# Rebuilt timetable, and expert outputs added into two arrays of one row a token by the scattering DMA, in place of six parts a token folded on VectorE

## The chip, the core and the metric

One core of one Trainium2 chip. The metric is the time of one execution on the device in microseconds, as the median of a few runs. The profile is that of one further execution, taken by the hardware profiler. Engine names: PE is the matrix engine (TensorE), DVE is VectorE, ACT is ScalarE, POOL is GpSimd, SP is SyncE, which here does nothing but issue DMAs.

## The reference, cut to what matters

One transformer layer in fp32 with a mixture of experts. 4 batches of 1024 tokens, width 256.

```
x = x + layernorm(attention(layernorm(x)))     # 16 heads of 128, causal, 4 batches
x = x + layernorm(moe(layernorm(x)))           # 16 experts, width 176, top 6 by softmax

h      = tokens x 256
scores = softmax(h @ gate_w.T);  w, idx = top_k(scores, 6)
y      = sum over a token's 6 experts e of  w_e * ((silu(h @ w_gate[e].T) * (h @ w_up[e].T)) @ w_down[e].T)
```

## The kernel before, in words

Every large product is made as three matmuls in fp32r on the high and the low part of both operands (names ending in h and l), so each operand is split once by ACT (high part) and DVE or POOL (rest).

**Attention block** (`attention`). 64 heads, four at a time, called a quad. A quad has 32 steps (`p = j * 8 + s`), and lists written out by hand set what each engine does in each. Between the steps of one batch lies the routing of the batch before. Routing works on units of two tiles of 128 tokens, four units a batch. A unit takes three turns on PE (`TURNS`): transposes, gate product, and as third turn (`k = 2`) the count of how many tokens ahead of each token chose each expert. DVE does some 40 small steps (`ROUTE_AT`), and `slotf` is the last: the row that each of a token's six copies takes in `sorted`, an HBM array of 224 pages of 128 rows, each page of one expert. SP spreads the normalised rows into `copies` (six copies a token, L157), POOL writes the expert number, the token's row and the weight behind each copy, and scatters them with 12 indirect DMAs a unit (`SENDS_AT`, L185, "sends"). SP works through one list (`body`): output, value and key weights for the heads ahead, the blanks of `sorted` in the first batch, `unit_store` (first residual to `out`, L149), `spread_rows`, `unit_load` (`rows`, L141, and `res`, L145, for the next unit). At a batch boundary SP stores `acc` to `projected` (L691), waits until it has landed (`acc_out`), loads the bias rows into `acc` (L695) and the next `x` (L680), and then the next weights.

**Expert block** (`experts`). A loop over slots, `SLOTS = range(-4, 225)`. In slot t PE transposes the hidden activations of page t (`bank_h`, L1642) and the inputs of page t+3 (`bank_x`, L1650), multiplies gate and up of page t+2 (`ps_gu`, L1661) and down of page t-1 (`bank_y`, L1673). ACT scales that into `y` (four buffers), and POOL scatters `y` of page t-1 to `parts` (L1392), an HBM array with six rows a token, one for each chosen expert. SP loads page t+6 (`xs`, L1319, and its three words a row, `tags`, L1321). In slots -4 to 11 the weights of an expert are loaded and split, one expert a slot.

The last four units are routed inside this loop, at slots counted from `UNIT`: SP's `unit_store` at 16, `spread_rows` at 33 and 40, `unit_load` at 41, and POOL's sends at 35 to 40 and 42 to 53. SP takes all these and the page loads in one order. From slot 63 on, pairs of tiles are finished as `PAIR = 68 + 12 g` says: SP loads a tile's six parts (`parts_load`, 768 KB, L1333 to L1337), DVE folds them (`sums`: three adds of 128x256 of rows 3 to 5 on rows 0 to 2, two more adds L1493 and L1497, then the statistics), DVE takes the root, ACT applies the layernorm (L1462), POOL adds the pair to `out` in HBM with an accumulating DMA (L1407). The last eight tiles are done behind the loop (`late`): eight loads of 768 KB (L1373), per tile an add of 128x768, two of 128x256 and a statistics step (`tail_sum`, L1586 to L1592), and per pair root, shift, ACT and an accumulating DMA (L1411).

Of the kernel before, what the change touches and what calls it, by code (L numbers as in the profile page):

```python
# [5 lines left out]
ALU = mybir.AluOpType  # L6
# [14 lines left out]
QT = 8  # L21
ROOT = 0x5f3759df
# [12 lines left out]
class Route:  # L35
# [8 lines left out]
    TAIL = ("top", "idx", "hit0", "hit1", "chosen", "rsum", "weight", "later", "over0", "over1", "place", "need", "before", "more",  # L44
            "start", "base", "taken", "shift", "room", "laters", "overs", "placed", "here", "picked", "slotf")
    NEAR = HEAD + TAIL
    FAR = sum(((name,) if name[:4] != "mean" else (name, "var" + name[4:], "bits" + name[4:], "guess" + name[4:]) + tuple(r + name[4:] for r in
              ("square_0_", "times_0_", "better_0_", "square_1_", "times_1_", "better_1_", "square_2_", "times_2_", "better_2_")) for name in HEAD), ()) + TAIL

    def __init__(self, nc, ctx, consts, x_d, acc_d, x1_d, xs_d, mark_d):  # L50
# [12 lines left out]
        self.upper = sb("upper", [P, P])  # L63
        self.ones = sb("ones", [P, P])
# [4 lines left out]
        self.dest = sb("dest", [P, TG, TOPK])  # L69
# [3 lines left out]
        self.xf = self.copies[:].rearrange("p k d -> p (k d)")[:, 0:2 * D].rearrange("p (c n) -> p c n", c=self.C)  # L73
# [14 lines left out]
        self.chosen = sb("chosen", [P, TG, E])  # L88
# [19 lines left out]
        self.rows_in = sem("rows_in")  # L108
        self.x1_out = sem("x1_out")
# [10 lines left out]
    def after(self, u, name):  # L120

        if u < self.near:
            return u * len(self.NEAR) + self.NEAR.index(name) + 1
        return self.near * len(self.NEAR) + (u - self.near) * len(self.FAR) + self.FAR.index(name) + 1

# [5 lines left out]
    def constants(self, sp):  # L131
        c = self.consts
        for dst, src in ((self.upper, c["upper"]), (self.ones, c["ones"]), (self.prior, c["prior"]), (self.gate, c["gate"]),
                         (self.eid, c["eid"]), (self.first, c["first"]), (self.dest, c["dest"])):
            sp.dma_start(dst[:], src).then_inc(self.const_in, DMA)

    def unit_load(self, sp, u, src=None):

        if u:
            sp.wait_ge(self.spread, u * TG * DMA)  # L140
        sp.dma_start(self.rows[:], self.acc_d[u // self.units][:, self.tiles_of(u)] if src is None else src).then_inc(self.rows_in, DMA)  # L141
        if u:
            sp.wait_ge(self.x1_out, u * DMA)
            sp.wait_ge(self.step, self.after(u - 1, "stats2b"))
        sp.dma_start(self.res[:], self.x_d[u // self.units][:, self.tiles_of(u)]).then_inc(self.rows_in, DMA)  # L145
# [5 lines left out]
    def spread_rows(self, sp, u, t):  # L151
# [4 lines left out]
        src = self.rows[:, t].unsqueeze(1).to_broadcast([P, TOPK, self.D])  # L156
# [6 lines left out]
    def pool_slots(self, pool, u):  # L163

        pool.wait_ge(self.step, self.after(u, "slotf"))
        pool.tensor_copy(self.slot[:], self.slotf[:]).then_inc(self.packed, 1)

    def pool_words(self, pool, u, t):
# [4 lines left out]
        pool.tensor_copy(copies[:, :, self.D].bitcast(I32), self.dest[:, t])  # L173
# [3 lines left out]
    def pool_send(self, pool, u, n):  # L177

        if u == 0 and n == 0:
            pool.wait_ge(self.blank_in, 8 * DMA)  # L180
# [6 lines left out]
    def pool_move(self, pool, u):  # L187

        pool.wait_ge(self.packed, u * 3 + 3)
        by = -TG * P * TOPK if (u + 1) % self.units else (2 * self.tiles - TG) * P * TOPK  # L190
# [3 lines left out]
    def act_root(self, act, u, k):  # L194

        act.wait_ge(self.step, self.after(u, f"mean{k}"))
        if u == 0 and k == 1:
            act.wait_ge(self.ready, 1)
# [4 lines left out]
    def act_apply(self, act, u, k):  # L203

        act.wait_ge(self.step, self.after(u, f"shift{k}"))
        src = self.rows if k == 1 else self.res
        for t in range(TG):
            act.activation(self.rows[:, t], src[:, t], ACT.Identity, bias=self.nb[:, t:t + 1], scale=self.rstd[:, t:t + 1]).then_inc(self.applied, 1)
# [12 lines left out]
    def evict(self, act, k, u, ps):  # L221

        if k == 0:
            act.wait_ge(self.sent, (u * 12 + 1) * DMA)
# [19 lines left out]
    def turn(self, pe, k, u, ps, ident):  # L244

        E = self.E
        if k == 0:
            pe.wait_ge(self.applied, u * 4 + 4)
            for c in range(self.C):
                for t in range(TG):  # L250
                    last = pe.transpose(ps[:, (c * TG + t) * P:(c * TG + t + 1) * P], self.rows[:, t, c * P:(c + 1) * P], ident[:])
# [5 lines left out]
        else:  # L257
            pe.wait_ge(self.step, self.after(u, "chosen"))
            for t in range(TG):
                p = ps[:, t * E:(t + 1) * E]  # L260
                pe.matmul(p, self.upper[:], self.chosen[:, t], start=True, stop=False)
                if t:
                    pe.matmul(p, self.ones[:], self.chosen[:, 0], start=False, stop=False)
                pe.matmul(p, ident[:], self.count[:], start=False, stop=True)
            p = ps[:, TG * E:(TG + 1) * E]
            pe.matmul(p, self.ones[:], self.chosen[:, 0], start=True, stop=False)
            pe.matmul(p, self.ones[:], self.chosen[:, 1], start=False, stop=False)
            last = pe.matmul(p, ident[:], self.count[:], start=False, stop=True)
# [5 lines left out]
    def vector_start(self, dve):  # L274
# [3 lines left out]
        dve.memset(self.eps[:], EPS)  # L278
        dve.wait_ge(self.const_in, 7 * DMA)
        dve.tensor_copy(self.here[:], self.first[:]).then_inc(self.ready, 1)  # L280

    def restart(self, dve, u, page):
# [3 lines left out]
        dve.memset(self.count[:], 0.0)  # L286
        dve.memset(self.room[:], float(P))
        dve.tensor_scalar(self.here[:], self.first[:], float(page * P), None, ALU.add).then_inc(self.ready, 1)

    def vector(self, dve, name, u):  # L290

        E = self.E
        rows, res, mv, lg, top, idx, hit, chosen = self.rows, self.res, self.mv, self.lg, self.top, self.idx, self.hit, self.chosen
        var, half, rstd = self.var[:], self.half[:], self.rstd[:]
# [6 lines left out]
        if name == "stats1a":  # L301
            dve.wait_ge(self.rows_in, (u + 1) * 2 * DMA)
# [12 lines left out]
        elif name[:5] == "shift" and k in "12":  # L315
            if u < self.near:
# [22 lines left out]
        elif name == "res":  # L339
            dve.wait_ge(self.applied, u * 4 + 2)  # L340
            last = dve.tensor_tensor(res[:], res[:], rows[:], ALU.add)
# [12 lines left out]
        elif name == "chosen":  # L354
            dve.wait_ge(self.step, self.after(u, "hit1"))
            last = dve.tensor_reduce(chosen[:], hit[:].rearrange("p t k e -> p t e k"), AX.X, ALU.add)
# [55 lines left out]
def attention(nc, route, x_d, wqk_d, wv_d, bqkv_d, wo_d, bo_d, ident_d, mask_d, acc_d, blank_d):  # L412
# [26 lines left out]
    def plain(j):  # L439
        v0, v1 = ((V, j % 2 * 2 + n) for n in range(2))  # L440
        if j % 2 == 0:
# [20 lines left out]
                (10, 3): ("hit1",), (11, 1): ("chosen",), (11, 4): ("rsum",), (12, 1): ("weight",), (13, 1): ("later",), (13, 3): ("over0",),  # L462
# [13 lines left out]
    with ExitStack() as ctx:  # L476
# [7 lines left out]
        ident = sb("ident", [P, P])  # L484
        mask = sb("mask", [P, T])
        bias = sb("bias", [P, 3, heads])
        x = sb("x", [P, tiles, D])
# [7 lines left out]
        w_raw = sb("w_raw", [P, 2, 2, C, DH])  # L495
        w = [sb(f"w{z}", [P, 2, 2, C, DH], F32R) for z in "hl"]
        wv_raw = sb("wv_raw", [P, 2, C, 2 * DH])
# [16 lines left out]
        acc = sb("acc", [P, tiles, D])  # L514

# [10 lines left out]
        acc_out = sem("acc_out")  # L526
# [110 lines left out]
        def _(sp):  # L637
# [10 lines left out]
            blanks = blank_d.shape[0] // (2 * quads)  # L648

            def body(n, i, after, b):  # L650
# [3 lines left out]
                for h in range(2):  # L654
                    if b is None:
                        rows = slice((i * 2 + h) * blanks, (i * 2 + h + 1) * blanks)
                        sp.dma_start(route.xs_d[rows], blank_d[rows]).then_inc(route.blank_in, DMA)
                    sp.wait_ge(wo_ok, n * 2 + h + 1)
                    sp.dma_start(wo_raw[:], wo_d[i * 2 + h]).then_inc(wo_in, DMA)
                    if after is not END:  # L660
                        sp.wait_ge(wv_ok, n * 2 + h + 1)
                        sp.dma_start(wv_raw[:, h], wv_d[(i * 2 + 2 if after is PLAIN else 0) + h]).then_inc(wv_in[h], DMA)
                    for j in range(2):
                        if j == 1 and b is not None:
                            if h == 0:
                                route.unit_store(sp, u)
# [1086 lines left out]
```

## Time and profile before

| | |
|---|---|
| median of 3 runs | 2681.54 us (2679.02 to 2684.69) |
| profiled execution, its own time | 2681.78 us |
| span of the profile | 2679.6 us |
| PE / DVE / ACT / POOL busy | 2460.7 / 1805.2 / 1489.2 / 1135.4 us |
| attention block / expert block | about 0 to 2014 us / 2014 to 2680 us |

The span is the time from the first to the last instruction of the profiled execution, and 2.2 us of its own time lie around it. "PEclk" is the clock that PE was granted, as a share of full speed (1.00 is the upper of its two levels, 0.50 the lower).

### The profile page before, as it was taken

How to read it: one execution, taken by the hardware profiler on the slowest of the kernel's cores; microseconds unless marked ns; L12 is line 12 of the kernel's file. 1: busy time of each engine (PE TensorE's matmuls, PEld its weight loads, DVE VectorE, ACT ScalarE, POOL GpSimd, SP SyncE). 2: the span in 40 equal slices, each digit the busy share in tenths (PEclk: the TensorE clock that was granted, in tenths of full speed). 3: DMA queues.
4: the chain of work that ended last, by engine and by line, in shares of the span. 5: the costliest groups of instructions: out<-in, count | busy, mean ns of one | idle time of the engine just before them, and what ended most of it. 6: DMA issues, size and time to landing. Idle time of an engine off the chain costs nothing. (4 is left out here: it accounts for less than half of the span.)

```text
span 2679.6 us, 50402 instructions
## 1 busy us (share of the span) xinstructions
PE 2460.7 (92%) x17152; PEld 2289.0 (85%) x17152; DVE 1805.2 (67%) x5056; ACT 1489.2 (56%) x3691; POOL 1135.4 (42%) x1417
## 2 busy tenths in 40 slices
PE   7999999999999999999999999999986987978894
PEld 6999998888889888989898888889885987878894
DVE  6766677677767776777778777677667545655565
ACT  4555555556555555555555555555554654655563
POOL 3333333234445343535353534444345444445343
PEclk9999999999999999999999999999997998999997
DMA  6232220111111112111111211111117446666565
GB/s 215 72 104 100 72 72 17 68 35 58 52 62 60 38 37 99 60 33 60 33 60 36 87 35 58 39 54 60 48 35 216 127 135 192 175 190 188 158 176 156
DMA packets 165253, 239.36 MB, mean 89 GB/s; under 512 B 48768, under 2 KB 125968, under 8 KB 164496
## 3 DMA queue, kind: packets, MB, share of 16 engines
q1 hardware_dynamic: 140656, 177.09, 21.4%
q0 software_dynamic: 24352, 59.05, 6.9%
q8 instruction: 148, 2.42, 0.4%
q14 instruction: 97, 0.79, 0.1%
HBM read 143.49 MB, written 96.07 MB: 89 GB/s over the span
## 5 line engine op out<-in xcount | busy, mean ns | idle before, releaser
L723 POOL TENSOR_SCALAR prob<-prob,rtotal 128x1024 f32<-128x1024 f32 (+7 forms) x512 | 385.5, 753 | 1090.1 <-DVE rtotal L921 1088.1
L970 DVE TENSOR_TENSOR pTl<-ps_t,pTh 128x512 fp32r<-128x512 f32 (+3 forms) x768 | 410.1, 552 | 153.0 <-ACT pTh L848 150.4
L794 ACT ACTIVATE prob<-ps_s,least 128x1024 f32<-128x1024 f32 (+7 forms) x512 | 377.7, 738 | 143.1 <-DVE least L916 141.9
L848 ACT ACTIVATE pTh<-ps_t 128x512 fp32r<-128x512 f32 (+3 forms) x768 | 348.2, 489 | 88.2 <-PE ps_t L1109 87.9
L916 DVE CUSTOM_DVE_ANT_0 ps_s<-ps_s,mask 128x1024 f32<-128x1024 f32 (+7 forms) x512 | 386.9, 756 | 8.6 <-PE ps_s L1060 8.2
L1109 PE MATMUL ps_t<-ident,prob 128*128 128x128 f32 x2304 | 346.5, 277 | 41.7 <-POOL prob L723 16.8
L1072 PE MATMUL ps_w<-pTh,vh 128*128 128x256 f32 (+1 forms) x1280 | 355.8, 278 | 13.8 <-DVE pTl L970 10.6
L1072 PE MATMUL ps_w<-pTh,vl 128*128 128x256 f32 (+1 forms) x1280 | 361.0, 282 | 0.0
L1072 PE MATMUL ps_w<-pTl,vh 128*128 128x256 f32 (+1 forms) x1280 | 359.8, 281 | 0.0
L1392 POOL DMA_INDIRECT parts<-y,tags x224 | 220.9, 986 | 265.3 <-ACT y L1450 246.5
L1109 PEld LDWEIGHTS ps_t<-ident,prob 128*128 128x128 f32 x2304 | 263.5, 142 | 78.5 <-POOL prob L723 36.1
L1060 PE MATMUL ps_s<-kTh,qTh 128*128 128x512 f32 (+5 forms) x768 | 296.6, 386 | 0.0
L803 ACT ACTIVATE aTh<-ps_w,bias 128x256 fp32r<-128x256 f32 x256 | 121.0, 473 | 275.7 <-PE ps_w L1072 274.4
L1072 PEld LDWEIGHTS ps_w<-pTh,vh 128*128 128x128 f32 x1280 | 242.4, 189 | 34.2 <-DVE pTl L970 20.4
L1060 PE MATMUL ps_s<-kTl,qTh 128*128 128x512 f32 (+5 forms) x768 | 263.1, 343 | 0.0
L1060 PE MATMUL ps_s<-kTh,qTl 128*128 128x512 f32 (+5 forms) x768 | 262.8, 342 | 0.0
L1072 PEld LDWEIGHTS ps_w<-pTl,vh 128*128 128x128 f32 x1280 | 242.9, 190 | 4.1
L1072 PEld LDWEIGHTS ps_w<-pTh,vl 128*128 128x128 f32 x1280 | 242.8, 190 | 0.0
L185 POOL DMA_INDIRECT sorted<-copies,slot x192 | 193.6, 1009 | 72.2 <-issue 40.6
L1545 DVE TENSOR_TENSOR hTl<-bank_h,hTh 128x256 fp32r<-128x256 f32 x224 | 94.7, 423 | 169.5 <-ACT hTh L1430 167.4
L926 DVE SCALAR_TENSOR_TENSOR aTl<-ps_w,bias,aTh 128x256 fp32r<-128x256 f32 x256 | 123.5, 482 | 90.1 <-ACT aTh L803 90.1
L1049 PE MATMUL ps_w<-xTh,wh 128*128 128x512 f32 x512 | 164.9, 403 | 1.7 <-DVE xTl L896 1.5
(216 smaller groups left out, 6117.3 us busy)
## 6 DMA issues: line engine op xcount, KB each, us to landing
sorted<-in_blank SPq DMA_DIRECT2D x8, 3626.0 KB, 13.8
xs<-sorted SPq DMA_DIRECT2D x224, 128.0 KB
copies<-rows SPq DMA_DIRECT2D x32, 768.0 KB, 4.6
shared<-parts SPq DMA_DIRECT2D x24, 768.0 KB, 5.3
w_raw<-in_wqk SPq DMA_DIRECT2D x64, 256.0 KB, 4.6
wv_raw<-in_wv SPq DMA_DIRECT2D x32, 256.0 KB, 4.7
wo_raw<-in_wo SPq DMA_DIRECT2D x32, 256.0 KB, 5.0
late<-parts SPq DMA_DIRECT2D x8, 768.0 KB, 9.0
```

What stands on the lines that cost most here:

```text
L185: pool.indirect_dma_start(self.xs_d, at, self.copies[:, n % 6], None).then_inc(self.sent, DMA)
L723: pool.tensor_scalar(e, e, rtotal[:, r % 4:r % 4 + 1], 1.0, ALU.mult, ALU.mult).then_inc(prob_ok, 1)
L794: act.activation(probs(r, nb * n).rearrange("p (b n) -> p b n", b=nb), ps_s[:, r % 2, 0:nb, 0:n], ACT.Exp, bias=least[:, r % 4:r % 4 + 1], ...
L848: act.activation(turned(0, s, 4 * n, nb)[:, :, half * P:(half + 1) * P], src, ACT.Copy).then_inc(tr_hi, 1)
L916: dve.tensor_tensor_reduce(sc, sc, mask[:, T - nb * n:].rearrange("p (b n) -> p b n", b=nb), 1.0, HUGE, ALU.add, ALU.min, least[:, r % 4:r ...
L926: dve.scalar_tensor_tensor(out=lo, in0=ps_w[:, at.bank(PV, g), 0:2 * P], scalar=bias[:, V, bass.ds(at.hb, 1)], in1=hi.bitcast(F32), op0=AL ...
L970: dve.tensor_tensor(lo, src, hi.bitcast(F32), ALU.subtract).then_inc(tr_lo, 1)
L1049: last = pe.matmul(ps, w[a][:, j, which, c], xT[z][:, c, part * BANK:(part + 1) * BANK], start=(k == 0 and c == 0), stop=(k == 2 and c == ...
L1060: last = pe.matmul(ps_s[:, r % 2, c, 0:n], qT[a][:, j, qs], kT[z][:, j, c * n:(c + 1) * n], start=(k == 0), stop=(k == 2))
L1072: last = pe.matmul(ps[:, q0:2 * P], v[a][:, kt, at.j], turned(z, 2 * n, kt, 1)[:, 0, q0:2 * P], start=(kt == 0 and k == 0), stop=(kt == 2 ...
L1109: last = pe.transpose(ps_t[:, u % 2, i * P:(i + 1) * P], probs(s, (QT - s) * P)[:, kt * P:(kt + 1) * P], ident[:])
L1392: pool.indirect_dma_start(y6_d, at, y[:, n % 4], None).then_inc(y_out[n % 4], DMA)
```

## The change

Parts of it, by place:

1. **Expert outputs.** `parts` goes. Two arrays `sums0` and `sums1` of one row a token (and 128 rows for padding) take its place, blanked by two loads in the first batch. Page n is scattered into `sums[n % 2]` by an indirect DMA that adds. Ahead of it POOL waits until page n-2, the one before on the same array, has landed. DVE adds the two arrays of a pair of tiles (one add of 128x512) in place of ten adds, and SP loads 256 KB per array and pair in place of 768 KB per tile.
2. **Timetable of the experts.** Units every 34 slots instead of 36; store at 20 instead of 16, spreads at 31 and 45, sends at 34 to 39 and 43 to 53; `unit_load` is split into `rows_load` at 30, which waits for the step `top`, and `res_load` at 49. `copies` is spread from `res`, where the second layernorm is now applied in place. Pairs begin six slots later, with the load two slots ahead.
3. **Third routing turn.** Two small DVE steps (`sofar0`, `sofar1`) keep a running count, and three fp32r matmuls take the place of eight in fp32.
4. **SP in attention.** Weight loads ahead of store and spreads; at a batch boundary the next weights ahead of `acc` and `x`, and no wait there for the stored `acc`.
5. **Between the blocks.** The first three experts' weights are loaded at the end of attention, one DMA an expert (zero padded) instead of three, and the first four routing steps of the first expert unit (`MID`) are done there. `ident` is kept, `shared` and `acc` are used by both blocks.

```diff
-        UNIT = [-2 + 36 * n for n in range(units)]
+        UNIT = [-2 + 34 * n for n in range(units)]
-        SPREAD_AT = (33, 40)
-        WORDS_AT = (34, 41)
+        SPREAD_AT = (31, 45)
+        WORDS_AT = (32, 42)
-        PAIR = [68 + 12 * g for g in range(12)]
+        PAIR = [74 + 12 * g for g in range(12)]
...
                     pool.wait_ge(y_ok, n + 1)
+                    if n >= SUMS:
+                        pool.wait_ge(y_out[(n - SUMS) % 4], ((n - SUMS) // 4 + 1) * DMA)
                     at = bass.IndirectOffsetOnAxis(ap=tags[:, n % 16, 0:1].bitcast(U32), axis=0)
-                    pool.indirect_dma_start(y6_d, at, y[:, n % 4], None).then_inc(y_out[n % 4], DMA)
+                    pool.indirect_dma_start(sums_d[n % SUMS], at, y[:, n % 4], None, compute_op=ALU.add).then_inc(y_out[n % 4], DMA)
...
-            pe.wait_ge(self.step, self.after(u, "chosen"))
-            for t in range(TG):
-                p = ps[:, t * E:(t + 1) * E]
-                pe.matmul(p, self.upper[:], self.chosen[:, t], start=True, stop=False)
-                if t:
-                    pe.matmul(p, self.ones[:], self.chosen[:, 0], start=False, stop=False)
-                pe.matmul(p, ident[:], self.count[:], start=False, stop=True)
...
+            pe.wait_ge(self.step, self.after(u, "sofar1"))
+            n = TG * E
+            sofar = self.sofar[:].rearrange("p t e -> p (t e)")
+            pe.matmul(ps[:, 0:n + E], self.lower[:], sofar, start=True, stop=False)
+            pe.matmul(ps[:, 0:n], self.upper[:], sofar[:, E:n + E], start=False, stop=False)
+            last = pe.matmul(ps[:, n:n + E], self.upper[:], sofar[:, n:n + E], start=False, stop=True)
...
-                a = late[h // 2][:, h % 2 * 2 + j]
-                dve.wait_ge(late_in[c], DMA)
-                half = a[:, 0:3].rearrange("p k d -> p (k d)")
-                dve.tensor_tensor(half, half, a[:, 3:6].rearrange("p k d -> p (k d)"), ALU.add).then_inc(t_sum, 1)
...
+                a = late[h // 2][:, :, h % 2 * 2:h % 2 * 2 + 2]
+                dve.wait_ge(late_in[h], SUMS * DMA)
+                for k in range(1, SUMS):
...
+                    dve.tensor_tensor(a[:, 0], a[:, 0], a[:, k], ALU.add).then_inc(t_sum, 1)
...
+                if last is END:
...
+                    for e in range(3):
+                        sp.dma_start(shared[:, e * both_d.shape[2]:(e + 1) * both_d.shape[2]], both_d[e]).then_inc(weights_in[e], DMA)
```

How the rows of three engines read before and after. The line numbers of the two kernels differ.

PE in an attention quad, the third routing turn. `upper`, `lower` and `ones` are constant triangles and ones, `chosen` and `sofar` are the marks of the chosen experts and their running count. Before:

```order
L261 MATMUL ps_t<-chosen,upper 128x16
L264 MATMUL ps_t<-count,ident 128x16
L261 MATMUL ps_t<-chosen,upper 128x16
L263 MATMUL ps_t<-chosen,ones 128x16
L264 MATMUL ps_t<-count,ident 128x16
L266 MATMUL ps_t<-chosen,ones 128x16
L267 MATMUL ps_t<-chosen,ones 128x16
L268 MATMUL ps_t<-count,ident 128x16
L1109 MATMUL ps_t<-ident,prob 128x128 x3
```

And after:

```order
L1136 MATMUL ps_w<-pTl,vh 128x128
L1136 MATMUL ps_w<-pTh,vl 128x128
L280 MATMUL ps_t<-sofar,lower 128x48
L281 MATMUL ps_t<-sofar,upper 128x32
L282 MATMUL ps_t<-sofar,upper 128x16
L1173 MATMUL ps_t<-ident,prob 128x128 x3
```

The turn keeps its place, with three matmuls in place of eight.

SP at the boundary of batches 0 and 1. `acc<-in_bo` restarts the accumulator, `x` is the next batch's input, `wo_raw`, `wv_raw` and `w_raw` are the next weights. Before:

```order
L141 DMA rows<-acc 128x512 [waits work_lo]
L145 DMA res<-in_attn_query 128x2x256
L691 DMA projected<-acc 128x1536 [waits work_lo]
L695 DMA acc<-in_bo 128x8x256 [waits rows_in,acc_out]
L680 DMA x<-in_attn_query 128x8x256 [waits tr]
L659 DMA wo_raw<-in_wo 128x512 [waits wo_ok]
L662 DMA wv_raw<-in_wv 128x512 [waits wv_ok]
L672 DMA w_raw<-in_wqk 128x512 [waits w_ok]
L149 DMA out<-res 128x2x256 [waits r_step]
```

And after, where `x`, `w_raw` and `wv_raw` are parts of `shared`:

```order
L163 DMA res<-in_attn_query 128x2x256
L157 DMA rows<-acc 128x512 [waits work_lo]
L756 DMA projected<-acc 128x1536 [waits work_lo]
L690 DMA wo_raw<-in_wo 128x512 [waits wo_ok]
L695 DMA shared<-in_wv 128x512 [waits wv_ok]
L701 DMA shared<-in_wqk 128x512 [waits w_ok] x2
L695 DMA shared<-in_wv 128x512 [waits wv_ok]
L167 DMA out<-res 128x2x256 [waits r_step]
L701 DMA shared<-in_wqk 128x512 [waits w_ok]
L690 DMA wo_raw<-in_wo 128x512 [waits wo_ok]
L677 DMA acc<-in_bo 128x8x256 [waits rows_in,acc_out]
L682 DMA shared<-in_attn_query 128x8x256 [waits tr]
```

The weights moved ahead of the wait for `acc_out` and of the two large loads.

SP in the first expert unit, from the second spread on. `copies<-rows` and `copies<-res` are that spread, which waits for the sends of the first tile, `rows` and `res` are the loads for the next unit, and each `xs` and `tags` are a page. Before:

```order
L157 DMA copies<-rows 128x6x256 [waits sent]
L1319 DMA xs<-sorted 128x256 [waits y_out1,x_t]
L1321 DMA tags<-sorted 128x3
L141 DMA rows<-projected 128x512 [waits spread]
L145 DMA res<-in_attn_query 128x2x256 [waits r_step,x1_out]
L1319 DMA xs<-sorted 128x256 [waits y_out2,x_t]
L1321 DMA tags<-sorted 128x3
```

And after:

```order
L175 DMA copies<-res 128x6x256 [waits sent]
L1373 DMA xs<-sorted 128x256 [waits y_out2,x_t]
L1375 DMA tags<-sorted 128x3
L1373 DMA xs<-sorted 128x256 [waits y_out3,x_t]
L1375 DMA tags<-sorted 128x3
L1373 DMA acc<-sorted 128x256 [waits y_out0,x_t]
L1375 DMA tags<-sorted 128x3
L1373 DMA acc<-sorted 128x256 [waits y_out1,x_t]
L1375 DMA tags<-sorted 128x3
L163 DMA res<-in_attn_query 128x2x256 [waits spread]
```

The spread itself moved from slot 40 of the unit, in which the sixth send was issued, to slot 45, five slots behind it. `rows` moved ahead of both spreads, and `res` four slots behind.

POOL among the sends of a second tile: `parts` and `sums` are the scatters of a page, `sorted<-copies` a send. Before:

```order
L1392 DMA parts<-y,tags 53248x256 [waits y_ok] x2
L185 DMA sorted<-copies,slot 28672x259
L1392 DMA parts<-y,tags 53248x256 [waits y_ok] x2
L185 DMA sorted<-copies,slot 28672x259
L1392 DMA parts<-y,tags 53248x256 [waits y_ok] x2
```

And after, where `acc` holds `y`:

```order
L1445 DMA sums<-acc,tags 4224x256 [waits y_out1,y_ok]
L204 DMA sorted<-copies,slot 28672x259
L1445 DMA sums<-acc,tags 4224x256 [waits y_out2,y_ok]
L1445 DMA sums<-acc,tags 4224x256 [waits y_out3,y_ok]
L204 DMA sorted<-copies,slot 28672x259
```

Each scatter has a wait of its own now, with the sends queued behind it.

## Rows read from the trace of the kernel before

**Rows 1.** Stages: start:end, length, busy time of PE, PEld, DVE, ACT, POOL, PEclk, DMA.

```profile
508.00:2014.00 1506.00, 1443.46 (x10093) 1328.99 (x10092) 1076.05 (x2867) 851.55 (x2042) 644.03 (x853) 0.99 0.17 54
2073.00:2642.00 569.00, 499.30 (x3488) 479.67 (x3487) 313.23 (x1209) 323.70 (x931) 276.83 (x304) 0.94 0.56 163
```

**Rows 2.** PE in order of time, a third routing turn: start, length, instruction.

```profile
563.49 0.34 PE L261 MATMUL ps_t<-chosen,upper 128*128 128x16 f32 x2
...
565.24 0.52 PE L1109 MATMUL ps_t<-ident,prob 128*128 128x128 f32 x3
```

**Rows 3.** POOL and PE at two batch boundaries; the wait ahead stands in brackets.

```profile
526.79 0.40 POOL L707 TENSOR_SCALAR w_raw<-w_raw 128x256 f32<-128x256 f32 x1 [5.51 <-DMA w_raw<-in_wqk]
...
529.97 1.12 PE L1109 MATMUL ps_t<-ident,prob 128*128 128x128 f32 x4 [4.24 <-POOL prob L723]
...
1035.63 1.12 PE L1109 MATMUL ps_t<-ident,prob 128*128 128x128 f32 x4 [3.17 <-POOL prob L723]
```

**Rows 4.** The stretches behind these two waits, columns as in rows 1.

```profile
530.00:533.40 3.40, 3.40 (x19) 3.40 (x20) 1.23 (x5) 0.60 (x1) 2.92 (x4) 0.60 0.00 0
...
1035.60:1042.40 6.80, 6.77 (x36) 6.78 (x37) 1.97 (x8) 2.29 (x7) 3.63 (x6) 0.58 0.01 2
```

**Rows 5.** SP and PE between the two blocks, in order of time.

```profile
2015.10 0.33 SPq L691 DMA_DIRECT2D projected<-acc  x1
...
2020.95 0.42 SPq L1319 DMA_DIRECT2D xs<-sorted  x1
...
2036.86 0.69 PE L1642 MATMUL bank_h<-e_ident,hid 128*128 128x128 f32 x2 [4.50 <-DVE hid L1564]
```

**Rows 6.** Waits of PE, 2073 to 2642: us in total, times, longest.

```profile
PE bank_x L1650 <- DMA tags<-sorted: 40.1, 9, 6.8
PE bank_h L1642 <- DVE hTl L1545: 17.9, 19, 3.3
PE bank_h L1642 <- DVE owner L1578: 4.9, 1, 4.9
```

**Rows 7.** Waits of SP's queue, 2073 to 2642, same columns.

```profile
SPq L157 <- DMA sorted<-copies,slot: 71.8, 4, 18.1
SPq L1337 <- DVE shared L1497: 61.1, 12, 8.4
SPq L1333 <- DMA parts<-y,tags: 38.8, 3, 21.8
```

**Rows 8.** A stall of PE and what followed, columns as in rows 1.

```profile
2498.00:2505.80 7.80, 1.00 (x7) 0.73 (x6) 0.64 (x2) 0.75 (x2) 1.49 (x2) 0.77 0.97 262
2505.80:2509.20 3.40, 3.40 (x16) 3.35 (x15) 1.10 (x3) 0.94 (x3) 0.00 (x0) 0.52 0.95 300
```

**Rows 9.** PE, first instruction of two neighbouring undisturbed slots.

```profile
2486.48 0.38 PE L1642 MATMUL bank_h<-e_ident,hid 128*128 128x128 f32 x2
...
2488.60 0.38 PE L1642 MATMUL bank_h<-e_ident,hid 128*128 128x128 f32 x2
```

**Rows 10.** Chain that ended last: the last scatter, from POOL's start to landing.

```profile
2643.49 2.40 DMA parts<-y,tags
```

**Rows 11.** The stretch in which that scatter's data moved, columns as in rows 1.

```profile
2645.00:2645.60 0.60, 0.00 (x0) 0.00 (x0) 0.00 (x0) 0.00 (x0) 0.00 (x0) 0.99 0.61 219
```

**Rows 12.** POOL's last accumulating DMA, 256 rows of 1 KB.

```profile
2671.54 1.20 POOL L1411 DMA_DIRECT2D out<-late  x1 [1.92 <-ACT late L1472]
```

**Rows 13.** The stretch in which its data moved, columns as in rows 1.

```profile
2673.00:2676.00 3.00, 0.00 (x0) 0.00 (x0) 0.00 (x0) 0.00 (x0) 0.00 (x0) 0.50 0.72 87
```

**Rows 14.** DVE in the tail, in order of time.

```profile
2650.05 0.96 DVE L1586 TENSOR_TENSOR late<-late 128x768 f32<-128x768 f32 x1 [9.29 <-DMA late<-parts]
...
2651.97 0.43 DVE L1592 BATCH_NORM_STATS2 c_stats<-late 128x6 f32<-128x256 f32 x1
...
2654.66 0.25 DVE L1610 BATCH_NORM_AGGREGATE c_mv<-c_stats 128x2 f32<-128x6 f32 x2
...
2669.95 0.16 DVE L1599 SCALAR_TENSOR_TENSOR c_bias<-c_mv,c_rstd 128x2 f32<-128x2 f32 x1 [0.60 <-ACT c_rstd L1468]
```

More of the change, by code:

```diff
@@ L21 @@
 QT = 8
+SUMS = 2
 ROOT = 0x5f3759df
@@ L648, in _, with restart, rows_ahead, body @@
             blanks = blank_d.shape[0] // (2 * quads)
-            def body(n, i, after, b):
+            def restart(b):
+                sp.wait_ge(route.acc_out, DMA * b)
+                sp.wait_ge(route.rows_in, ((b - 1) * quads + 1) * DMA)
+                sp.dma_start(acc[:], bo_d.unsqueeze(1).to_broadcast([P, tiles, D])).then_inc(acc_in, DMA)
+            def rows_ahead(b, before):
+                sp.wait_ge(tr, b * (heads * UH + ULN) + ULN + (0 if before is None else before * quads * len(TURNS)))
+                sp.dma_start(x[:], x_d[b + 1]).then_inc(x_in, DMA)
+            def body(n, i, after, b, late):
                 u = n - quads
[L654 to L657, printed above, removed]
+                def out_load(h):
                     sp.wait_ge(wo_ok, n * 2 + h + 1)
                     sp.dma_start(wo_raw[:], wo_d[i * 2 + h]).then_inc(wo_in, DMA)
+                def value_load(h):
                     if after is not END:
@@ L672, in body, with blanks_out @@
                         sp.dma_start(w_raw[:, j], wqk_d[ahead]).then_inc(w_in[j], DMA)
[L673 to L684 removed]
+                def blanks_out(h):
+                    if b is None:
+                        if i and h == 0 and i <= SUMS:
+                            sums = sums_d[i - 1]
+                            sp.dma_start(sums, blank_d[0:sums.shape[0], 0:D]).then_inc(route.blank_in, DMA)
+                        rows = slice((i * 2 + h) * blanks, (i * 2 + h + 1) * blanks)
+                        sp.dma_start(route.xs_d[rows], blank_d[rows]).then_inc(route.blank_in, DMA)
@@ new lines, in body, with batch, late @@
+                blanks_out(1)
+                if b is not None:
+                    route.spread_rows(sp, u, 1)
+                    if i < quads - 1:
+                        route.rows_load(sp, u + 1)
+                if i == quads - 1 or b is not None:
+                    route.res_load(sp, u + 1)
+            def batch(b, before, last):
+                def late():
+                    if b:
+                        restart(b)
+                    if last is LAST:
+                        rows_ahead(b, before)
+                for i in range(quads):
+                    body(b * quads + i, i, PLAIN if i < quads - 1 else last, before, None if i else late)
@@ L1019, in _ @@
             stream(dve, head)
+            for name in route.MID:
+                route.vector(dve, name, route.near)
         @block.tensor
@@ L1377, in _ @@
         def _(pool):
-            for j in range(3):
-                last = pool.memset(raw_dn[j][:, 1], 0.0)
-            last.then_inc(zeroed, 1)
             pool.memset(owner[:], 0).then_inc(zeroed, 1)
@@ L1729 @@
         "bo": np.tile(a["attn_b_o"], (P, 1)),
-        "wgu": both,
-        "wdn": back,
+        "both": both,
         "gate": a["ffn_gate_w"].reshape(E, C, P).transpose(2, 1, 0),
```

374 lines of the change are left out of this document (193 added, 181 removed).

## Prediction

> **What bounds the kernel now.** I read the stages first, since an average over both blocks would hide that they have different limits [rows 1]. In attention PE is busy 1443 of 1506 us at a granted clock of 0.99. It is the bound there, and what the change can win is PE work and the few waits of PE. In the loop of the experts PE is busy 499 of 569 us at 0.94, and 70 us are waits. An undisturbed slot takes 2.12 us, all of it PE [rows 9], so the slots that are not undisturbed are the loss.
>
> The table of PE's waits tells what ends them: 40.1 us in nine waits for `tags` of a page, 4.9 us in one wait for the page owners, 17.9 us in nineteen waits for DVE's `hTl` [rows 6]. The first two are late loads, and the table of SP's queue says why [rows 7]. SP issues in one order, and stands 71.8 us at the second spread until the first tile's sends have landed, 61.1 us at `parts` loads until DVE has folded an earlier tile, and 38.8 us until a scatter has landed. A page load is issued about five slots ahead of its use, so only a long stand shows in PE. Around 2500 us the reader sees one whole: PE works 1.00 of 7.80 us while the DMA engines are at 0.97, and then 3.40 us at a granted clock of 0.52, near the lower level [rows 8]. The second part is the hidden price: 3.40 x 0.48 = 1.6 us more a stall.
>
> **The change, part by part.** The sum is made against the profiled execution, 2681.8 us (its median beside it: 2681.5).
>
> *Third routing turn.* Eight fp32 matmuls run as 16 instructions from 563.49 to 565.24, 1.75 us, 0.11 each [rows 2]. Three fp32r instructions are 0.33. The saving is 1.42 us a unit, 17.0 for the 12 units in attention and 5.7 for the four in the experts. Nothing hides it: PE has no slack in a quad. Two small steps on DVE are added ahead of it; they have a step's room in `ROUTE_AT`, and DVE is busy 1076 of 1506 us [rows 1]. If they came late PE would wait and the term would be nothing, its lower bound.
>
> *Batch boundary.* PE waits 4.24 and 3.17 us for POOL's `prob`. POOL has just stood 5.51 us for the key weights, whose split is ahead of that `prob` in its order [rows 3], and SP loads them only after the wait for the stored `acc`, the bias rows and `x`. Behind the two waits PE runs 3.40 us at 0.60 and 6.80 us at 0.58 [rows 4], which costs 3.40 x 0.40 + 6.80 x 0.42 = 4.2 us. With the weights ahead of these loads both go: 11.6 us, of which I take 11. Late next is the bias load, now behind `out<-res`; it is not needed before the first output product of the batch, and the bounds are 0 and 11.6.
>
> *Between the blocks.* SP ends its issue of `projected` at 2015.43 and issues the first page at 2020.95 [rows 5]. The 5.5 us between hold the wait for the store, the identity and one expert's three weight loads, all of which leave that place. Behind it PE waits 4.50 us for `hid` of a first page whose expert weights are still being loaded and split. The loads go, the split stays, and I take 3 of it. Together 8.5, between 5 and 10.
>
> *Late loads in the experts.* The ten waits of 40.1 + 4.9 us go if SP no longer stands: the second spread now stands five slots (10.6 us) behind the last send of the first tile instead of in its slot, the pair loads wait for an accumulating DMA that was issued eight slots before, and `res` is loaded four slots behind the spread. With 1.6 us of lower clock each that is 45.0 + 16 = 61. I take all of it here, and price what may come back as a rival. Bounds: 0 and 61.
>
> *Fewer folds.* For a pair DVE does one add of 128x512 and two statistics in place of ten adds and two statistics. Only what PE waits for DVE counts, 17.9 us [rows 6]. DVE's other steps are squeezed by the shorter unit (five routing steps a slot from slot 28 on), so I take a quarter, 4.5, between 0 and 17.9.
>
> *The adding scatter.* No row shows an indirect DMA that adds. From below: the plain one lands 2.40 us after POOL's start [rows 10], and its data take 0.60 x 0.61 = 0.37 us of the DMA engines [rows 11]. From above: an accumulating DMA of 256 rows, twice as many, takes 3.0 x 0.72 = 2.2 us of them [rows 13], half of which is 1.1. So 128 added rows land after 2.40 + 0.7 = 3.1 us by that estimate; the whole 256 rows started at 2671.54 and moved until about 2675.3 [rows 12, 13], which with the 0.5 us that the plain scatter takes from its data's end to its landing [rows 10, 11] is 4.2, the upper end for quiet engines. POOL waits for page n-2, two slots earlier: 4.24 us. At 3.1 nothing waits, at 4.2 just nothing. But the engines aren't quiet. Their busy share of 0.56 over 569 us [rows 1] is 319 us; 211 scatters add 150, and 24 loads of 768 KB that become 256 KB take off some 24 x 512 KB at 262 GB/s [rows 8], 48 us. 421 us in a stage of some 505 is 0.83. Where a scatter is late, the sends and the next scatter behind it on POOL are late too, and with four buffers of `y` ACT stops after two more slots. I take 12 us lost, between 0 and 59 (a landing of 4.8 us on the mean: 4.8 / 2 - 2.12 = 0.28 a slot, 211 slots).
>
> For the landing of such a DMA the Trainium skill has a rule on its page "DMA: Bandwidth & Descriptors", section "Anatomy of one DMA — SWDGE (gpsimd) path": about 2.0 us fixed and bytes at 436 GB/s. That is 2.3 us for 128 KB, which agrees with the plain scatter's 2.40, and 2.6 for 256 KB, where the accumulating rows here give about 4.2. By the page the loss of 12 us would be nothing and the sum 2564; the trace speaks against it.
>
> *Blanking.* Two arrays of 4.3 MB are blanked in the first batch's second and third quad, behind the quad's first weight loads in SP's order; the cover is that weights are loaded a quad ahead of their use. I cost it at nothing; if it delayed one weight load, the 4 us of a boundary's wait is the price.
>
> *Tail.* Before, a pair costs DVE (2669.95 - 2650.05) / 4 = 5.0 us [rows 14]. After, it is one add of 128x512 (two thirds of the 0.96 for 768: 0.64), two statistics of 0.43, the 0.25 and the 0.16: 1.9 us. The four accumulating DMAs then set the pace, 2.2 us each of the DMA engines [rows 13]. Against 4 x 5.0 = 20 stand 1.9 + 3 x 2.2 = 8.5, a gain of 11.5. The first load is 512 KB in two DMAs instead of 768, which take from the last landing, 2643.49 + 2.40, to 2650.05, 4.2 us [rows 10, 14]; I put it at 1 us less, and the last four scatters, before one behind the other at once, now go in pairs of 3.1 us, which I put at 2.5 more. Together 10, between 7 and 13.
>
> **Sum.** 17.0 + 11 + 8.5 + 61 + 4.5 + 5.7 - 12 + 10 = 105.7, and 2681.8 - 105.7 = 2576 us.
>
> **The rivals.** *The scatter's landing becomes the pace (slower).* With two arrays in turn a slot can't be shorter than half a landing. From 4.24 us on this is longer than PE's 2.12, and POOL's wait sets the loop. Without the 12 us the sum is 2564, 117.7 under the time before; over 211 slots that is 0.56 a slot, so at a landing of 2 x 2.68 = 5.4 us all is lost. At 6.0 the loop would lose 0.88 x 211 = 186, and the time is 2750. For it speaks that rows are scattered over 4 MB, where the accumulating DMA seen went to rows in order, and the share of 0.83; against it the 3.1 us, from which it is 2.3 to the turning point. I give 0.05. In between, at a mean of 4.8, the time is 2564 + 59 = 2623: 0.12.
>
> *The stands of SP come back elsewhere.* The order of SP is still one queue: half of 61 back gives 2606. For it: page loads still stand behind every other load in that order, and the units are two slots closer together. Against it: the second spread has 10.6 us of room and the pair loads eight slots, 17 us. 0.16.
>
> *Attention gives nothing.* If the added DVE steps or the late bias rows make PE wait as long as it does now, 28 are missing and the time is 2604. Against it: DVE has 430 us of idle time in the stage. 0.10.
>
> *More goes than I count.* If all 17.9 of DVE's waits go and the scatter costs nothing, 2576 - 13 - 12 = 2551, or less: 0.08.
>
> The forecast itself, 2558 to 2594, gets 0.49. The range of 8 in 10 reaches from 2540 to the case of a mean landing of 4.8 with some more, 2632. A measurement of this kernel tells 0.2% (5.4 us) from no change. Only the slower rival and the piece just short of its turning point lie there: faster 0.93, within 0.2% 0.02, slower 0.05.
>
> **What would show it.** Turn: three matmuls in 0.3 us ahead of the next `prob` transposes. Boundary: no wait of PE above 1 us there, and the clock at 1.00 behind it. Blocks: first `bank_h` about 22 - 8.5 = 13 us after SP's last `projected` (before: 2036.86 - 2015.10 = 22). Experts: the waits for `tags` gone from PE's table, no stand of SP at the spreads or pair loads, slots of 2.12. Scatter: POOL's waits ahead of it short, landings of 3 to 4 us, DMA share near 0.8. Tail: the last out some 10 us nearer to the last scatter. It is wrong if POOL waits for `sums` in most slots, if SP stands as long at new places, or if the boundaries wait for another load.

## The result, and the profile after

The changed kernel takes 2663.7 us (median of 4 runs, 2660.3 to 2664.3) against 2681.7 for the kernel before: a ratio of 0.993, 95% interval 0.9913 to 0.9947. It is faster, by 18 us where 106 were forecast, and the time lies above the range given (2540 to 2632).

The profiled execution has a span of 2662.5 us. First the stages, with the columns of [rows 1]: attention behind its first batch, then the loop of the experts behind the weight splits.

```profile
508.00:1975.00 1467.00, 1412.53 (x9840) 1296.94 (x9839) 1065.74 (x2869) 845.68 (x2026) 636.91 (x844) 1.00 0.17 55
2040.00:2630.00 590.00, 505.81 (x3445) 463.33 (x3443) 286.47 (x1114) 317.12 (x936) 402.77 (x306) 0.97 0.76 137
```

Attention runs at PE's bound as before, now at a clock of 1.00. In the loop PE still waits for 84 us of 590, POOL's busy time has grown, and the DMA engines' share has gone from 0.56 to 0.76.

To split the span, two rows of the kernel before that were not shown yet: PE's last matmul of attention and ACT's last eviction of an expert page.

```profile
2014.07 0.28 PE L1083 MATMUL ps_w<-woh,aTl 128*128 128x256 f32 x1
2641.91 0.47 ACT L1450 ACTIVATE y<-bank_y,tags 128x256 f32<-128x256 f32 x1 [0.69 <-PE bank_y L1673]
```

And the changed kernel, PE's last matmul of attention, SP's last store and first page, PE's first `bank_h` (all as in [rows 5]), and ACT's last eviction.

```profile
1990.12 0.28 PE L1147 MATMUL ps_w<-woh,aTl 128*128 128x256 f32 x1
...
1991.16 0.32 SPq L756 DMA_DIRECT2D projected<-acc  x1
1993.12 0.33 SPq L1373 DMA_DIRECT2D xs<-sorted  x1
...
2001.76 0.44 PE L1685 MATMUL bank_h<-ident,hid 128*128 128x128 f32 x2
...
2629.44 0.47 ACT L1504 ACTIVATE acc<-bank_y,tags 128x256 f32<-128x256 f32 x1 [1.84 <-DMA sums<-acc,tags]
```

From these rows, with the spans 2679.6 and 2662.5 (in us; the forecast column adds up the prediction's own terms for each stretch):

| stretch | before | after | change | forecast |
|---|---|---|---|---|
| attention, to PE's last matmul | 2014.1 | 1990.1 | -24.0 | -28.0 |
| to the first `bank_h` | 22.8 | 11.6 | -11.2 | -8.5 |
| loop, to the end of the last eviction | 605.5 | 628.1 | +22.6 | -59.2 |
| tail | 37.2 | 32.6 | -4.6 | -10.0 |

Attention and the stretch between the blocks came near the forecast, the tail gave half of it, and the loop went the other way, 82 us off. Its forecast was -61 - 4.5 - 5.7 + 12.

The waits of PE from 2040 to 2630 us (us in total, times, longest), which answer to [rows 6], and below them those of SP's queue, which answer to [rows 7]:

```profile
PE bank_h L1685 <- DVE hTl L1589: 70.0, 59, 4.1
PE bank_x L1693 <- DVE e_xTl L1595: 4.8, 10, 0.8
```

```profile
SPq L1370 <- DMA sums<-acc,tags: 224.0, 137, 4.8
SPq L175 <- DMA sorted<-copies,slot: 31.8, 4, 9.4
SPq L1392 <- DMA out<-shared: 25.4, 6, 5.3
```

The waits for `tags` are gone, as forecast: SP's stands at the spread have fallen from 71.8 to 31.8 us and none reaches PE. They are not gone, though, and at the pair loads SP now stands 25.4 us for an accumulating DMA to `out`; the prediction had named it as a sign that no stand would be left at either place. SP's largest entry is now the wait of page loads for old scatters (224.0 us), with pages still loaded in time. But in the place of 40 us of late loads stand 70 us behind DVE's `hTl`, and DVE itself waits for ACT's `hTh`. DVE and ACT say in the same stretch, and POOL from 2005 us on:

```profile
DVE hTl L1589 <- ACT hTh L1482: 262.3, 183, 5.7
ACT acc L1504 <- DMA sums<-acc,tags: 167.9, 117, 4.2
```

```profile
POOL sums L1445 <- ACT acc L1504: 105.1, 94, 3.0
POOL sums L1445 <- DMA sums<-acc,tags: 39.2, 23, 4.7
```

ACT waits for a landed scatter to free a `y` buffer, and POOL, by this table, mostly for ACT. Read as it stands, this says that four buffers are too few. The chain of waits in order of time shows more (start, length, piece):

```profile
2541.17 5.71 DMA sums<-acc,tags
...
2546.96 0.48 ACT acc L1504
...
2547.61 3.77 DMA sums<-acc,tags
```

with POOL's rows in the same place:

```profile
2541.17 1.55 POOL L1445 DMA_INDIRECT sums<-acc,tags  x1 [1.53 <-ACT acc L1504]
2543.02 1.55 POOL L1445 DMA_INDIRECT sums<-acc,tags  x1 [0.31 <-issue]
2547.61 1.55 POOL L1445 DMA_INDIRECT sums<-acc,tags  x1 [3.03 <-ACT acc L1504]
2549.46 1.55 POOL L1445 DMA_INDIRECT sums<-acc,tags  x1 [0.30 <-issue]
```

The scatter at 2541.17 lands at 2546.88. Two things wait for that landing: ACT, which may now fill that page's buffer with the page four later, and POOL, whose next scatter but one goes to the same array. POOL starts at 2547.61, 0.73 us behind the landing. What it scatters then is the page two after that of 2541.17, while ACT has just evicted the page four after it. So ACT's eviction can't have been what POOL needed, though the row names it, being the later of two events. Two pages take one landing and 0.73 us. The group of all scatters gives the sizes (ns of the issue, shortest, median, longest; then us from the start to the landing, which the view has for 56 of the 224):

```profile
L1445 POOL DMA_INDIRECT sums<-acc,tags x224: 1538/1554/2211, 2011.6 to 2635.4; - x112
DMA to landing us min/median/max: 3.6/3.9/6.9
```

The issue is 1.55 us, where [rows 12] have 1.20 for a direct accumulating DMA and the plain scatter takes 0.97 (run with the plain DMA, below). Landing and restart are 3.9 + 0.73 = 4.6 us at the median, already over the 4.24 of two slots, and each late landing adds to it: by the landing events of the trace the mean is 4.37 us. In the whole loop 111 of the 219 scatters for which the trace has that landing start 0.7 to 0.8 us behind the landing of the page two before, about one in two. In these rows the other one follows it directly, at 2543.02 and 2549.46.

The tail, with the pieces that answer to [rows 10, 12, 14]: the last scatter from its start to its landing (chain), DVE's first add, and the last out.

```profile
2635.39 3.68 DMA sums<-acc,tags
```

```profile
2642.75 0.69 DVE L1631 TENSOR_TENSOR late<-late 128x512 f32<-128x512 f32 x1 [16.48 <-DMA late<-sums]
```

```profile
2653.43 1.20 POOL L1464 DMA_DIRECT2D out<-late  x1 [0.54 <-ACT late L1526]
```

The tail proper, from the last landing to the end, is 2662.5 - 2639.1 = 23.4 us against 2679.6 - 2645.9 = 33.7. But the last landing is 9.2 us behind the last eviction, before 3.5: POOL was pages behind when the loop ended.

### The profile page after: what moved, and what is told of

Same layout as the page of the kernel before. It is cut to its first block and busy times, and to the rows that moved or that the text cites. A ratio compares the mean times of both kernels' runs of the same rounds, so it can differ in the third digit from the quotient of the medians.

```text
span 2662.5 us, 50055 instructions
## 1 busy us (share of the span) xinstructions
PE 2445.5 (92%) x16944; PEld 2249.2 (84%) x16944; DVE 1765.4 (66%) x4953; ACT 1479.5 (56%) x3693; POOL 1264.7 (48%) x1414
## 3 DMA queue, kind: packets, MB, share of 16 engines
q0 software_dynamic: 45856, 59.05, 13.1%
## 5 line engine op out<-in xcount | busy, mean ns | idle before, releaser
L1445 POOL DMA_INDIRECT sums<-acc,tags x224 | 351.3, 1568 | 177.6 <-ACT acc L1504 105.1
L1504 ACT ACTIVATE acc<-bank_y,tags 128x256 f32<-128x256 f32 x224 | 106.6, 476 | 203.6 <-DMA sums<-acc,tags 167.9
## 6 DMA issues: line engine op xcount, KB each, us to landing
sums<-in_blank SPq DMA_DIRECT2D x2, 4224.0 KB, 21.5
```

The lines of the kernel that those rows point to most:

```text
L1445: pool.indirect_dma_start(sums_d[n % SUMS], at, y[:, n % 4], None, compute_op=ALU.add).then_inc(y_out[n % 4], DMA)
L1504: act.activation(y[:, n % 4], ps_y[:, n % 2], ACT.Copy, scale=tags[:, n % 16, 2:3]).then_inc(y_ok, 1)
```

## The experiments

All kernels are the changed kernel with an edit. Times are medians of 4 runs, ratios to the kernel before, which gave 2682.0 us beside the first four and 2679.7 beside the last three, so differences of 2 us between these two series are not read. The theory (A) is that the landing of an adding scatter, through POOL's wait for page n-2, paces the loop. Against it stood B, POOL's longer issue; C, the load on the DMA engines; and later D, too few buffers of `y`.

**Three arrays.**

```diff
-SUMS = 2
+SUMS = 3
```

> The changed kernel with three arrays instead of two, so that POOL waits for the landing of page n-3. The sums are complete; one more blanking load of 4.3 MB, one more 256 KB load and one more add of 128x512 a pair. Theory A (a scatter's landing and POOL's restart behind it pace two pages: 3.94 + 0.73 = 4.7 us quiet, some 5.2 on the mean, against 4.24): three slots are 6.36 us, the wait stops binding, slots fall to 2.1 to 2.3, and the time to 2575 to 2605. Theory B (POOL's issue, 1.57 us instead of 0.96, and its sends are the bound): POOL does the same work, and the time stays at 2650 or above. Theory C (the DMA engines' load is the bound): the load grows, and the time stays or rises.

Measured: 2600.9 us, ratio 0.970 (0.9686 to 0.9718), 63 us faster than with two. POOL's work is the same and the DMA engines have more to do, so the wait for the pair carried these 63 us, and B and C as the main cause fall. Only 17 of 209 scatters still start 0.7 to 0.8 us behind the landing that they wait for. The time lies in A's band, but near its upper end, and a slot of 562.3 / 224 = 2.51 us on the mean is longer than the 2.1 to 2.3 that A expected. POOL's row keeps its length, and the loop is 562.3 us (first `bank_h` to the end of ACT's last eviction):

```profile
L1445 POOL DMA_INDIRECT sums<-acc,tags x224: 1539/1557/2022, 2012.4 to 2567.4; - x112
...
2001.65 0.38 PE L1685 MATMUL bank_h<-ident,hid 128*128 128x128 f32 x2
...
2563.51 0.47 ACT L1504 ACTIVATE acc<-bank_y,tags 128x256 f32<-128x256 f32 x1 [0.68 <-PE bank_y L1716]
```

**Plain scatter, two arrays.** The addition of a token's expert outputs is left out.

```diff
-y[:, n % 4], None, compute_op=ALU.add)
+y[:, n % 4], None)
```

> The changed kernel with a plain indirect DMA in place of the adding one, two arrays and the wait for page n-2 kept. It leaves out the addition of a token's expert outputs: later pages overwrite earlier ones. Theory A: a plain landing of 2.4 us with the restart of 0.7 is 3.1 against 4.24, so the wait is hidden and the time falls to 2570 to 2595. Theory B: POOL's issue is 0.96 again, so the time falls as far. Theory C: the data take 0.37 us of the DMA engines again, so it falls as well. It shows what the timetable is worth without the adding DMA; if it stays above 2640, the timetable itself is the loss.

Measured: 2570.7 us, ratio 0.958 (0.9567 to 0.9599). The wait is still in the program and costs 4 us at most, by the next run, and the timetable itself is no loss. A, B and C all expected this fall, so the run doesn't tell them apart.

**Plain scatter, three arrays.** Both edits; the addition is left out here too.

> As the run before with three arrays, so plain scatter and wait for page n-3 (the addition is left out here too). Theory A: no wait is left to remove, so within 5 us of the plain one with two arrays, and at most 15 us faster than the adding one with three. Theory B: much faster than the adding one with three arrays, by 40 us or more, since only the issue differs. Theory C: as B, since only the data's time differs.

Measured: 2567.1 us, ratio 0.957 (0.9558 to 0.959). Against the plain one with two arrays it is 4 us, as A said. But against the adding one with three it is 34 us, where A allowed 15 and B or C asked for 40: once the pair wait is gone, something of the adding DMA is left that is not the wait. The plain run's rows, POOL's issue and the loop's two ends:

```profile
L1445 POOL DMA_INDIRECT sums<-acc,tags x224: 957/971/1452, 2010.7 to 2536.4; - x112
...
2000.68 0.63 PE L1685 MATMUL bank_h<-ident,hid 128*128 128x128 f32 x2
...
2534.72 0.47 ACT L1504 ACTIVATE acc<-bank_y,tags 128x256 f32<-128x256 f32 x1 [0.69 <-PE bank_y L1716]
```

The loop is 534.5 us, 71.0 less than before. That is the forecast of this loop without the scatter, 61 + 4.5 + 5.7 = 71.2.

**Four arrays.** With the fourth blanked as well.

```diff
-SUMS = 2
+SUMS = 4
...
-                        if i and h == 0 and i <= SUMS:
-                            sums = sums_d[i - 1]
+                        if h == 0 and i < SUMS:
+                            sums = sums_d[i]
```

> The changed kernel with four arrays (the fourth blanked in the first quad), so that POOL waits for page n-4, whose landing ACT has waited for anyway. Theory A: as with three arrays, or a few us faster where landings are late, and a few slower for one more load and add a pair: 2570 to 2605. Theories B and C: 2650 or above.

Measured: 2607.0 us, ratio 0.972 (0.9704 to 0.9737), 6 us slower than three and 2 above A's band. Three were enough. The fourth adds a load and an add a pair; that these are the 6 us is not shown.

**Two arrays, eight buffers of `y`.** The test of the row that names ACT.

```diff
-        y = acc[:, 0:4]
+        y = [acc[:, j] for j in range(4)] + [shared[:, (12 + j) * D:(13 + j) * D] for j in range(4)]
...
+        def buf(n):
+
+            return n % 4 if n < 16 else n % 8
```

> The changed kernel, two arrays and the wait for page n-2 kept, with eight buffers of y instead of four from page 16 on (the four more lie in a part of shared that is free by then). Its profile names ACT's wait for y's buffer as the largest, 167.9 us. Theory A (POOL's wait for page n-2 paces the loop, and ACT's wait only follows it): buffers don't shorten a landing, so the time stays at 2645 to 2665. Theory D (four buffers of y are too few for a landing of 4 us, the rows mean what they name): ACT no longer waits, and the time falls to 2600 to 2620.

Measured: 2656.8 us, ratio 0.991 (0.9896 to 0.9929), 5 to 7 us better than four buffers. From 2040 to 2600 us ACT's waits for a landing fell by two thirds (from 155.7 to the sum of these two rows, 54.4 us), and the time hardly moved; POOL's waits are now named as what they are:

```profile
ACT shared L1512 <- DMA sums<-shared,tags: 31.5, 20, 3.7
ACT acc L1512 <- DMA sums<-acc,tags: 22.9, 20, 2.9
```

```profile
POOL sums L1453 <- DMA sums<-acc,tags: 34.1, 22, 2.7
POOL sums L1453 <- DMA sums<-shared,tags: 33.9, 22, 3.2
```

D falls as the main cause. As many scatters as before, 109 of 222, start 0.7 to 0.8 us behind the landing of page n-2, and POOL only fell further behind: a scatter starts 13.6 us after its eviction at the median, where it was 5.4 with four buffers. In the same stretch PE's waits for `hTl` fell from 67.2 to 33.0 us, but 22.4 us of late loads came back (13.6 for `tags`, 8.8 for the page owners), with SP's page loads waiting 229.6 us for old scatters.

**Three arrays, eight buffers.** Both edits.

> Three arrays and eight buffers of y. What three arrays leave against the plain scatter (2601 against 2567) lies in the slots with sends, where a scatter of 1.57 and a send of 0.99 with 0.3 between them are 3.2 us on POOL a slot. If that is a queue that four buffers can't hold (theory E), eight hold it, POOL catches up between the units, and the time falls to 2575 to 2590. If it is the DMA engines' load in these slots (theory C), landings stay late, and it stays at 2595 or above.

Measured: 2587.9 us, ratio 0.966 (0.9647 to 0.9679), 11 to 13 us better than three arrays with four buffers and inside theory E's band, near its upper end. The loop's ends:

```profile
2001.29 0.63 PE L1693 MATMUL bank_h<-ident,hid 128*128 128x128 f32 x2
...
2550.38 0.47 ACT L1512 ACTIVATE shared<-bank_y,tags 128x256 f32<-128x256 f32 x1 [0.69 <-PE bank_y L1724]
```

It is 549.6 us long, so the four more buffers give back 12.7 us. That they hold the queue of scatters and sends on POOL, as E has it, and not late landings, is borne out by the run with three arrays and four buffers: 52.6 of some 55 us that ACT waits for a landing lie in the four stretches with sends, and the landings there are no longer than elsewhere (4.6 us on the mean in both). What queues is seen in the changed kernel's stretch of sends, POOL's rows:

```profile
2206.86 1.57 POOL L1445 DMA_INDIRECT sums<-acc,tags  x1 [0.30 <-issue]
2208.74 0.99 POOL L204 DMA_INDIRECT sorted<-copies,slot  x1 [0.30 <-issue]
2210.03 1.57 POOL L1445 DMA_INDIRECT sums<-acc,tags  x1 [0.30 <-issue]
```

A page with a send is 3.17 us of POOL, against 2.12 of PE. The last 15.1 us against the plain scatter (549.6 - 534.5) stay open between POOL's issue and the DMA engines, whose share was 0.88 from 2040 to 2530 in this run (first row) and 0.60 in the loop of the plain one (second):

```profile
2040.00:2530.00 490.00, 457.01 (x3294) 440.82 (x3293) 281.74 (x1088) 309.39 (x896) 386.16 (x293) 0.97 0.88 166
```

```profile
2040.00:2534.00 494.00, 472.20 (x3417) 455.57 (x3417) 289.62 (x1116) 319.32 (x926) 274.21 (x303) 0.98 0.60 167
```

**The timetable with `parts`.** Everything but the two arrays: six rows a token, plain scatter and folds of before.

```diff
-        PAIR = [74 + 12 * g for g in range(12)]
-        ROOT_AT = 6
+        PAIR = [70 + 12 * g for g in range(12)]
+        ROOT_AT = 12
...
-                    if n >= SUMS:
-                        pool.wait_ge(y_out[(n - SUMS) % 4], ((n - SUMS) // 4 + 1) * DMA)
...
+                for c, q in tiles_at(t):
+                    if q == -3:
+                        parts_load(c)
```

> All of the change but the two arrays: parts, six rows a token, the plain scatter and the folds of before, in the new timetable (pairs at 70 + 12 g, a tile's load two slots later than before), with all other edits kept. Theory A: the timetable and the attention are worth what the plain scatter showed, 2567, less the tail's 6 us and the folds' and loads' 5 to 15: 2578 to 2590, so the two arrays alone lose some 75 us. The rival: the loads of 768 KB hold up SP's queue as before (61 and 39 us of stands), and the time is 2615 or above.

Measured: 2582.3 us, ratio 0.964 (0.9623 to 0.9655), the lowest time with the full computation (three arrays with eight buffers are 6 us above it, and the intervals overlap), and some 80 us under the changed kernel. So the half of the change that replaces `parts` costs some 80 us, and the rest gains some 98. SP's queue in this run, from 2005 to 2550, shows that the 768 KB loads hold it up little now:

```profile
SPq L1376 <- PE bank_x L1701: 174.6, 142, 6.6
...
SPq L1390 <- DMA parts<-acc,tags: 22.6, 4, 8.3
...
SPq L1394 <- DVE shared L1550: 3.7, 11, 0.4
```

SP's largest wait is for PE to free a page buffer, which means that it is ahead. Of the stand for DVE's folds 3.7 us are left, where it was 61.1 before. The load two slots later is the edit that bears on it; it was not tried by itself.

## Why the prediction was wrong

*What failed.* The term of the adding scatter: 12 us, with 59 as its upper bound, where the runs show 628.1 - 534.5 = 93.6 in the loop, and some of the tail. The 12 itself was taken between these bounds without a row that gives its size. Three parts of the term were wrong.

1. *The landing.* I took 3.1 us from the plain 2.40 and 0.7 of data, and 4.2 as the upper end on quiet engines. The median is 3.9, the mean 4.37 and the least 3.6. POOL's issue is 0.6 us longer when it adds (1.55 against 0.97), which the estimate left out; with it 2.40 + 0.7 + 0.6 would have been 3.7.
2. *The restart.* I set the landing against 4.24 us, as if POOL started at the landing. It starts 0.73 us later. With it even the quiet 3.7 or 3.8 of the chain are over the limit.
3. *The place of a late landing.* I priced late landings as exceptions that the buffers take up in part. But a landing above 4.24 - 0.73 = 3.5 us, which is all of them, adds to POOL's lag, and once that lag has filled the buffers each adds to the time. Of the 93.6 us, 65.8 are the pair wait (628.1 - 562.3), 12.7 come back with eight buffers, which is put down to POOL's queue, and 15.1 are open.

The rival in between gave 2623 at a mean landing of 4.8 us, and the slower one began at 5.4. The mechanism is theirs, and the time ended between the two; together they had 0.17. With the restart in it, the turning point would have stood at a landing of 5.36 - 0.73 = 4.6, and the mean of 4.37 would have cost (4.37 + 0.73) / 2 - 2.12 = 0.43 a slot, 91 us over 211 slots. That this is near the 93.6 is in part chance, as the three arrays put only 65.8 down to the wait.

The Trainium skill's rule on its page "DMA: Bandwidth & Descriptors", section "Anatomy of one DMA — SWDGE (gpsimd) path" (2.0 us and bytes at 436 GB/s) gives an estimate of 2.3 us for this scatter's 128 KB. The trace has 3.9 at the median for the adding one, so the measurement decides against it here.

*Late loads, folds, turns in the experts.* Forecast 71.2 together, and the plain scatter's loop shows 71.0. So near a match is in part luck. Of the 71.0, 46.4 are idle time of PE (76.3 before, 29.8 in the plain run with three arrays) and 24.6 are its busy time, at a granted clock of 0.97 against 0.94. The waits for `tags` and for the page owners, 45.0 us, are gone as forecast. PE's waits for `hTl` are not fewer (24.1 us before, 25.5 in the plain run), so the 4.5 for fewer folds were not seen.

*Third turn.* Forecast 1.42 us a unit, on the ground that the two added steps of DVE have room; the prediction says that PE would wait if they came late. The turn itself went as forecast. These are PE's rows, and DVE's row of the second added step, `sofar1`:

```profile
559.67 0.17 DVE L384 TENSOR_TENSOR sofar<-sofar,chosen 128x16 fp32r<-128x16 f32 x1
```

```profile
559.59 0.28 PE L1136 MATMUL ps_w<-pTh,vl 128*128 128x128 f32 x1
559.98 0.26 PE L280 MATMUL ps_t<-sofar,lower 128*128 128x48 f32 x1
560.08 0.26 PE L281 MATMUL ps_t<-sofar,upper 128*128 128x32 f32 x1
560.19 0.26 PE L282 MATMUL ps_t<-sofar,upper 128*128 128x16 f32 x1
560.31 0.54 PE L1173 MATMUL ps_t<-ident,prob 128*128 128x128 f32 x3
```

Three matmuls take 0.33 us instead of 1.75. But the first starts 0.39 us behind the matmul ahead of it. The kernel before had 0.12 there, by the row ahead of those in [rows 2]:

```profile
563.37 0.28 PE L1072 MATMUL ps_w<-pTh,vl 128*128 128x128 f32 x1
```

From that matmul to the next `prob` it is 0.72 us against 1.87, so 1.15 of this unit are left of 1.42. What holds the first matmul back is the step that it waits for: `sofar1` ends at 559.84, 0.15 us ahead of it, and the same 0.15 lies there in all 12 units of attention. So the added step does come late, by 0.3 us in ten units and 0.6 in two. Together the 12 units give 13.1 of the 17.0 us, which accounts for the 4 by which attention missed. In the four units of the experts the first matmul starts 0.12 us behind the one ahead of it, and the turn gives 1.45 a unit.

*Batch boundaries.* The waits of 4.24 and 3.17 us [rows 3] are gone. In the stretches around these places PE is busy and at full clock, where [rows 4] had 0.60 and 0.58:

```profile
522.00:536.00 14.00, 13.79 (x108) 12.98 (x107) 10.26 (x30) 9.11 (x25) 9.16 (x12) 1.00 0.25 73
1020.00:1036.00 16.00, 15.29 (x110) 13.78 (x108) 11.88 (x35) 10.49 (x27) 8.66 (x10) 1.00 0.46 149
```

*Between the blocks.* Forecast 8.5, measured 11.2. SP's gap from store to first page fell from 5.5 to 1.6 us (1991.48 to 1993.12), and PE's wait of 4.50 us for the first `hid` is gone whole, where I took 3 of it. These two make 8.4; what gave the other 2.8 is open.

*Tail.* Forecast 10, measured 4.6. From the last landing to the end it is 10.3, where the forecast had 12.5: the first load takes 3.7 us instead of 4.2 (2639.07 to 2642.75), and from DVE's first add to the last out it is 10.7 against 21.5. The scatters land 5.7 us later behind the last eviction, where I had 2.5. That, too, is the scatter's term.

## What to carry to other kernels

Price a wait that closes a loop (a DMA that must land before the next one on the same rows is issued) by the whole loop: issue, data, landing and the issuing engine's restart, divided by the number in flight. Where that comes near the pace of the bound engine, add one to the number in flight before anything else; here a third array gave 63 us back, though the kernel that keeps `parts` is faster still. And where two waits are released by one event, the table names one of them: give that one more room and see whether the time moves.

## What the runs showed of the hardware

An indirect DMA of 128 rows of 1 KB takes POOL 0.97 us to issue when it writes and 1.55 us when it adds. With the DMA engines otherwise quiet it lands 2.40 us after the start when it writes [rows 10]; when it adds, the quickest one seen, in the loop, took 3.6 us. The next DMA on POOL that waits for it starts 0.73 us after the landing. The same pages in the loop load the DMA engines to 0.60 when they are written to three arrays, and to 0.88 when they are added (three arrays, eight buffers).
